# A graph layer and a routed feed-forward layer: node table of 64-row end, one normalisation with a ratio, scans and half-precision slot tables

### Which function is being tuned?

```python
def layer(x):
    x = x + gnn(layernorm(x), W, W_root, bias, edge_index, edge_type)
    return x + ffn(layernorm(x))          # ffn normalises its own input again

def gnn(x, W, W_root, bias, (src, dst), edge_type):      # 8 types
    seg = dst * 8 + edge_type
    mean = segment_sum(x[src], seg) / maximum(count(seg), 1)
    return relu(einsum('nri,rio->no', mean, W) + x @ W_root + bias)

def ffn(xt, Wr, br, ln_g, ln_b, W1, b1, W2, b2):          # 8 experts
    probs = softmax(xt @ Wr + br)
    top_p, top_idx = top_k(probs, 2)
    weights = top_p / top_p.sum()
    xn = (xt - mean(xt)) * rsqrt(var(xt) + 1e-5)
    xe = xn * ln_g[e] + ln_b[e]
    y = gelu(xe @ W1[e] + b1[e], exact) @ W2[e] + b2[e]
    return sum over the two experts of weights * y
```

### What was edited?

The DRAM node table and its last store have 64 rows for the last tile instead of 53 (the 11 more are never gathered). Stage B reads the ring slot as `need % RING` from one register load and no longer loads a second table; its weight staging lies in `x_first`, and x's first group is loaded into it within stage B. Stages C and D are one block. The node is normalised once: std and the inverse for both normalisations come from one variance (the second variance is v/(v+eps)), ScalarE writes `xn` directly, the logits of the turned `xn` are multiplied by `stretch`. The next group's root is taken between evictions. The choice runs over tiles 0 to 19 and then 20 to 24. The step-wise scans are `tensor_tensor_scan`; the integer shifts are additions of a large number; the rank matmuls are in half precision. The slot tables hold node numbers as half-precision halves (ScalarE multiplies, GpSimd no longer does); the weights go instead as 8 columns of their own into `xn_table`, whose rows grow from 256 to 264 numbers. The load of `b2_rows` moves from stage C to the start of stage E, and stage E copies each slot's weight out of the gathered rows.

```diff
+    TABLE_LAST = -(-LAST // 16) * 16
-    y_table = nc.dram_tensor("y_table", (N * R, D), F32).ap()
+    y_table = nc.dram_tensor("y_table", (((NT - 1) * P + TABLE_LAST) * R, D), F32).ap()
-    xn_table = nc.dram_tensor("xn_table", (NT * P, D), F32).ap()
+    xn_table = nc.dram_tensor("xn_table", (NT * P, D + NX), F32).ap()
...
                         sp.dma_start(y_last[:, 2 * q * D:2 * (q + 1) * D],
-                                     ystage[0:LAST, (NT - 1) % 2, 2 * q:2 * (q + 1), :].rearrange("p r d -> p (r d)")
+                                     ystage[0:TABLE_LAST, (NT - 1) % 2, 2 * q:2 * (q + 1), :].rearrange("p r d -> p (r d)")
                                      ).then_inc(y_stored[(NT - 1) % 2], 16)
...
+        x_first = sb("x_first", [P, TG, D], F32)
...
-            wstage = [sb(f"wstage{k}", [P, HALF_H], F32, s3) for k in range(2)]
+            x_first_f = x_first[:].rearrange("p t d -> p (t d)")
+            wstage = [x_first_f[:, k * HALF_H:(k + 1) * HALF_H] for k in range(2)]
...
-                            out=gathered[:, t % RING, :], out_offset=None, in_=y_table[:, :],
+                            out=gathered[:, (t + 1) % RING, :], out_offset=None, in_=y_table[:, :],
...
+                    act.wait_ge(w_lo, PIECES)
+                    act.dma_start(x_first[:], row_group(0, TG, x)).then_inc(x_first_loaded, 16)
...
-                                  gathered[:, ds(slot[p % UNROLL], 1), :].rearrange("p a d -> p (a d)"),
+                                  gathered[:, ds(need[p % UNROLL] % RING, 1), :].rearrange("p a d -> p (a d)"),
...
-                    load(0)
                     load(1)
-                    sp.dma_start(b2_rows[:], a["L0_ffn_b2"].partition_broadcast(P)).then_inc(b2_loaded, 16)
+                    load(2)
...
+                    sp.wait_ge(gate_ready, 1)
+                    sp.dma_start(row_group(0, NT, xn_table)[:, :, D:D + NX], gate).then_inc(gate_stored, 16)
                     sp.wait_ge(x1_stored, 16 * (NG + 1))
+                    sp.wait_ge(xn_stored[0], 16 * ((NG + 1) // 2))
+                    sp.wait_ge(xn_stored[1], 16 * (NG // 2))
+                    sp.wait_ge(gate_stored, 16)
...                  (ScalarE)
+                    root(0)
+                    for g in range(NG):
+                        act.wait_ge(shift_ready, g + 1)
+                        wait_from_first(act, xn_stored[g % 2], 16 * (g // 2))
+                        normalize(g, 0)
+                        for t in range(1, TG):
+                            normalize(g, t)
+                            keep(g, t - 1)
+                            if t == TG - 2 and g + 1 < NG:
+                                root(g + 1)
+                        keep(g, TG - 1)
                     act.wait_ge(gap_ready, 1)
                     nc.scalar.activation(ratio[:], gap[:], ACT.Exp).then_inc(ratio_ready, 1)
+                    for u in range(2 * NG):
+                        act.wait_ge(tile_hots, u + 1)
+                        wait_from_first(act, hots_used, u - 1)
+                        for t in range(TG):
+                            no = u // 2 * TG + t
+                            ins = nc.scalar.activation(slot_hot[:, u % 2, t, 1, :], slot_hot[:, u % 2, t, 0, :], ACT.Copy,
+                                                       scale=tok_c[:, no:no + 1])
+                        ins.then_inc(token_hots, 1)
...                  (TensorE)
+                    turn(0)
+                    for n in range(NT):
+                        if n + 1 < NT:
+                            turn(n + 1)
+                        pe.wait_ge(kept, n + 1)
+                        bank, at = divmod(n, EARLY_T)
+                        for c in range(KC):
+                            mm = pe.matmul(p_logit[bank][:, at * NX:(at + 1) * NX], xn_t[:, n % 4, c * P:(c + 1) * P],
+                                           wr[:, c, :], start=(c == 0), stop=(c == KC - 1))
+                        mm.then_inc(tile_logit, 1)
...                  (VectorE)
+                    residual(0)
+                    moments(0)
+                    for g in range(NG):
+                        if g + 1 < NG:
+                            residual(g + 1)
+                        roots(g)
+                        if g + 1 < NG:
+                            moments(g + 1)
+                    dve.wait_ge(iotas_ready, 5)
+                    logits_of(0, 0, EARLY_T)
+                    link(dve, choose(0, EARLY_T))
+                    logits_of(1, EARLY_T, NT)
+                    choose(EARLY_T, NT).then_inc(chosen_ready, 1)
...
+                    link(dve, V.tensor_tensor_scan(scan[:].rearrange("p e t -> p (e t)"), not_first[:].rearrange("p e t -> p (e t)"),
+                                                   p_tot[:, 0:flat], 0.0, ALU.mult, ALU.add))
...
-                        V.tensor_tensor(tile_hot[:, k, :, :], iota_slot[:].unsqueeze(1).to_broadcast([P, TG, ST]),
+                        V.tensor_tensor(slot_hot[:, k, :, 0, :], iota_slot[:].unsqueeze(1).to_broadcast([P, TG, ST]),
...
-                        V.tensor_tensor(tile_vals[:, k, :, 1, :], tile_hot[:, k, :, :],
-                                        wk[:, k, tiles].unsqueeze(2).to_broadcast([P, TG, ST]), ALU.mult).then_inc(weight_vals, 1)
...                  (stage E)
+                @block.sync
+                def _(sp):
+                    sp.dma_start(b2_rows[:], a["L0_ffn_b2"].partition_broadcast(P)).then_inc(b2_loaded, 16)
...
+                            V.tensor_copy(gate_now[:, s % 4:s % 4 + 1], rows[:, par, ds(expert + D, 1)]).then_inc(gate_kept, 1)
...
-                            V.tensor_scalar(y[:, par, :], y0[:], slot_w[:, ds(s, 1)], None, ALU.mult).then_inc(y_ready, 1)
+                            V.tensor_scalar(y[:, par, :], y0[:], gate_now[:, s % 4:s % 4 + 1], None, ALU.mult).then_inc(y_ready, 1)
```

More of the change, by code:

```diff
@@ L704, in build, with row_group @@
         w2 = sb("w2", [P, 2 * NX, HC // 2, 2, D], F16)
+        TG = 5
+        NG = NT // TG
+        assert NT == TG * NG and NG % 2 == 1 and NG >= 3
+        def row_group(t, n, ap):
+            return ap[ds(t * P, n * P), :].rearrange("(t p) d -> p t d", p=P)
+        x_first = sb("x_first", [P, TG, D], F32)
+        x_in_loaded, x_first_loaded = [sem("x_in_loaded0"), sem("x_in_loaded1")], sem("x_first_loaded")
         with ExitStack() as s3:
@@ L775, in tiles_of @@
                     def tiles_of(p):
-                        need = nc.values_load_multi_w_load_instructions(
+                        return nc.values_load_multi_w_load_instructions(
                             tile_need[0:1, p:p + UNROLL], engines=(ENG.PE,), min_val=0, max_val=ET,
                             skip_runtime_bounds_check_because="a tile's number and one")[1]
[L779 to L782, removed]
                     tiles_needed = pe.alloc_register("tiles_needed")
@@ L786, in _ @@
                         if p % UNROLL == 0:
-                            need, slot = tiles_of(p)
+                            need = tiles_of(p)
                         pe.wait_ge(hots_weighed, p + 1)
@@ L836, in build, with arr @@
         slot_add = sb("slot_add", [P, ST], F32)
-        slot_w = sb("slot_w", [P, ST], F32)
         tile_expert = sb("tile_expert", [P, ST], I32)
-        b2_rows = sb("b2_rows", [P, NX, D], F32)
         b2_loaded = sem("b2_loaded")
[L841 to L847, removed]
-        with ExitStack() as s4:
[L851 to L862, removed]
+        with ExitStack() as s4:
+            def arr(name, shape, dt=F32):
+                return sb(name, [P] + list(shape), dt, s4)
+            x_in = arr("x_in", [2, TG, D])
+            xn = arr("xn", [2, TG, D])
+            xn_t = arr("xn_t", [4, D])
+            stats, mv = arr("stats4", [TG, 6]), arr("mv4", [2, TG, 2])
+            var_eps, std, rstd = (arr(n, [2, 2, TG]) for n in ("var_eps4", "std4", "rstd4"))
+            shift, stretch = arr("shift", [2, TG]), arr("stretch", [NT])
+            iota_e, iota_slot, trash = arr("iota_e", [NX]), arr("iota_slot", [ST]), arr("trash", [1])
+            later_h, ones_h = arr("later_h", [P], F16), arr("ones_h", [P], F16)
+            not_first = arr("not_first", [NX, NT])
+            valid, far, tok_c = (arr(n, [NT]) for n in ("valid", "far", "tok_c"))
+            hot_k = x_first_f[:, 0:2 * NT * NX].rearrange("p (k t e) -> p k t e", k=2, e=NX)
+            top = [arr(f"top{k}", [NT]) for k in range(2)]
+            rest, both, gate = (x_first_f[:, (2 + n) * NT * NX:(3 + n) * NT * NX].rearrange("p (t e) -> p t e", e=NX) for n in range(3))
+            assert 5 * NT * NX <= TG * D
+            which, gap, ratio, one_more = (arr(n, [NT]) for n in ("which", "gap", "ratio", "one_more"))
+            wk = arr("wk", [2, NT])
+            chosen = arr("chosen", [NX, NT], F16)
+            rounded, tiles_f, end_e, begin_e = (arr(n, [NX]) for n in ("rounded", "tiles_f", "end_e", "begin_e"))
+            where = arr("where", [2, NT])
```

(127 more changed lines are left out.)

219 lines of the change are left out of this document (59 added, 160 removed).

### Where does the old version spend its time?

How to read it: one execution, slowest core, us unless ns; L and a number is a source line. 1 busy time by engine, 2 the same in 40 slices (tenths; PEclk the granted TensorE clock), 3 DMA queues, 4 the chain that set the end, 5 groups by cost and what they waited for, 6 DMA issues and landing times. The chain is left out here.

```text
span 1155.9 us, 21255 instructions
## 1 busy us (share of the span) xinstructions
PE 880.6 (76%) x5619; PEld 591.8 (51%) x5619; DVE 729.5 (63%) x1869; ACT 352.6 (31%) x1036; POOL 545.1 (47%) x537
## 2 busy tenths in 40 slices
PE   5899993676667577676667773735899997999994
PEld 2455541443434344344444442634688786787783
DVE  5687763566666666657666655767466664666662
ACT  3233220001101101101100001730576774676672
POOL 1000000777777777777777772004244443344442
PEclk9899996656666866667777777558899998999997
DMA  6544442444544444444443335510132332223331
GB/s 213 203 165 164 166 176 75 130 139 146 148 142 146 141 148 146 136 145 145 148 132 104 105 106 185 181 48 5 30 51 49 49 52 43 38 50 51 49 51 19
DMA packets 68433, 127.71 MB, mean 110 GB/s; under 512 B 10906, under 2 KB 43442, under 8 KB 68198
## 3 DMA queue, kind: packets, MB, share of 16 engines
q0 software_dynamic: 29520, 65.96, 23.2%
q1 hardware_dynamic: 24790, 43.42, 10.2%
q10 hardware_dynamic: 14016, 16.97, 4.8%
HBM read 86.57 MB, written 39.75 MB: 109 GB/s over the span
## 5 line engine op out<-in xcount | busy, mean ns | idle before, releaser
L749 POOL DMA_INDIRECT gathered<-y_table,row_idx x391 | 384.3, 983 | 313.3 <-POOLq L225 194.5
L792 PE MATMUL p_sum<-gathered,hot_w 128*128 x830 | 347.7, 571 | 175.0 <-SPq L740 155.1
L792 PEld LDWEIGHTS p_sum<-gathered,hot_w 128*128 128x128 f32 x830 | 209.1, 277 | 313.6 <-issue 283.5
L814 DVE TENSOR_TENSOR acc<-p_sum,acc 128x256 f32 x415 | 176.0, 424 | 186.5 <-PE p_sum L792 182.8
L1292 PE MATMUL p_h<-xe_h,w1h 128*128 128x128 f16 x896 | 175.9, 222 | 10.8 <-issue 6.9
L1292 PE MATMUL p_h<-xe_h,w1l 128*128 128x128 f16 x896 | 175.9, 221 | 0.0
L1292 PE MATMUL p_h<-xe_l,w1h 128*128 128x128 f16 x896 | 175.8, 222 | 0.0
L1303 PE MATMUL p_y<-w,h_h 128*128 x448 | 172.8, 386 | 2.5 <-DVE h_l L1364 2.5
L802 DVE TENSOR_SCALAR hot_w<-iota_row,dst_rel,weight 128x128 f32<-128x128 f32 x415 | 150.6, 364 | 15.7 <-PEq L225 15.7
L1253 ACT ACTIVATE h<-p_h,params 128x128 f32<-128x128 f32 x448 | 127.8, 368 | 99.4 <-PE p_h L1292 99.4
L337 PE MATMUL p_y<-wgh,xt 128*128 128x512 f16 x400 | 130.5, 388 | 7.1 <-DVE xt L481 4.4
(11 more groups left out here) (235 smaller groups left out, 927.3 us busy)
## 6 DMA issues: line engine op xcount, KB each, us to landing
y_table<-ystage SPq DMA_DIRECT2D x48, 512.0 KB, 2.6
wstage<-in_L_ffn_W ACTq DMA_DIRECT2D x64, 256.0 KB, 2.9
gathered<-y_table,row_idx POOLq DMA_INDIRECT x391, 2.8
out<-acc SPq DMA_DIRECT2D x5, 640.0 KB
xn_table<-xn SPq DMA_DIRECT2D x5, 640.0 KB, 3.2
x_in<-in_x SPq DMA_DIRECT2D x4, 640.0 KB, 5.1
wg<-in_L_gnn_W SPq DMA_DIRECT2D x8, 256.0 KB, 6.3
xs<-in_x SPq DMA_DIRECT2D x1, 1280.0 KB
```

Of the source, the lines that this page charges most:

```text
L749: pool.indirect_dma_start(out=gathered[:, t % RING, :], out_offset=None, in_=y_table[:, :], in_offset=bass.IndirectOffsetOnAxis(ap=row_idx ...
L792: pe.matmul(p_sum[p % SUMS][:, 0:D], hot_w[:, p % HOTS, :], gathered[:, ds(slot[p % UNROLL], 1), :].rearrange("p a d -> p (a d)"), start=T ...
L814: V.tensor_tensor(here, p_sum[p % SUMS][:, 0:D], here, ALU.add).then_inc(added, 1)
```

### How long did it take before?

| | |
|---|---|
| median of 3 runs | 1155.29 us (1155.19 to 1157.49) |
| the profiled execution | 1157.65 us, its span 1155.9 us |
| busy share over the span: TensorE, VectorE, ScalarE, GpSimd | 76%, 63%, 31%, 47% |
| gather of edge rows, GpSimd | 391 issues, 983 ns each, 384.3 us |
| DMA queue of SyncE and ScalarE issues from 182 to 197 us | 25 to 29 GB/s in nearly every slice |
| granted TensorE clock (of full speed): 0 to 180 us; 725 to 760 us; 760 to 800 us; 860 to 1100 us | 0.98; 0.50; 0.64; 0.98 |
| TensorE busy in the same stretches | 160.29 of 180; 25.96 of 35; 16.14 of 40; 232.87 of 240 us |

### What did the forecast say?

The gather stage runs at GpSimd's pace and the expert stage at TensorE's, both unchanged, so cuts ahead of or between them show in full. Savings 12 + 12 + 10 + 4 - 3 = 35 us gave 1120 us, range 1108 to 1131.

### Faster or slower?

New time over old: 0.9602, so faster.

The changed kernel takes 1110.38 us (median of 4 runs, 1108.6 to 1111.4) against 1156.26 us before (1155.19 to 1157.49): ratio 0.9602, 95% interval 0.9585 to 0.9618, or 45.9 us less. The forecast was 1120 us. The profiled execution of after took 1111.24 us, its span is 1109.5 us.

A forecast was written before the change was run, and what follows sets the result against it.

The forecast's parts named there:

- The table's end: Boundary before edge gathers: 53-row stores use one DMA engine; 64 rows spread over all 16, so gathers start 12 us sooner.
- The node stage: Between gathers and experts: x's first group already there, one ScalarE pass instead of two, no second root on path; 12 us saved.
- the TensorE term: Node stage: what remains is TensorE at 1.55 us per tile at the half clock, 39 us, after some 7 us start.
- Choice and ranking: Last logits to slot loop: only a 5-tile choice left (3 us off), scans, half-precision ranks, fewer steps about 7; 10 us saved.
- The slot loop: Slot-table loop of 21.6 us: VectorE loses 0.9 of its 1.9 us per unit; 4 us saved in all.
- the penalties: Slot loop: ScalarE's five multiplies and the two-buffer round trip hold 1.35 us per unit; gate 2 us, expert numbers 1.7 us inside.
- What is given back: 3200 weight pieces of 32 bytes must land before the block ends, and b2's load meets the first gathers; 3 us lost.
- The rival: Expert gathers: small weight pieces and 264-number rows make 56 slots wait 0.8 us each; 10 us slower, 1165 us; chance of slower 0.02.
- The expert stage: After the slot tables: runs at TensorE's pace and was expected not to change in length.

### Why was the prediction right, and where it fell short?

The forecast of 1120 us (1108 to 1131) held the measured 1110.38 us, near its lower end. Its direction and its main terms were right. Its sum of 35 us saved was 11 short of the 45.9 measured: by the marks of the two traces its terms came to 43.4 us instead of 35, and the other 2.5 us lie in stages whose length varies from execution to execution by more than that.

**The main cause.** Two things make up nearly all of the 45.9 us. First, 12.7 us: the last rows of the node table go to DRAM through sixteen DMA engines instead of one, and the gathers of edge rows wait for them. The kernel before with only its table given 64 rows took 1142.4 us, 13.6 less than before; the changed kernel with 53 rows again took 1122.81 us, 12.4 more than with 64. Second, 32.3 us between the gathers and the finished slot tables, a chain that everything behind it waits for: the node stage (x added, normalisation, router logits) gave 16.0 us, the choice and ranking of experts 10.3, and the loop that builds the slot tables 6.0. Both show in full because the gather stage between them (507.9 us before, 508.3 after) and the expert stage behind (346.3 and 343.0) keep their length, within what they vary by between executions. For the 12.7 us and for some 11 of the node stage's 16.0 single edits show the cause; the rest is read from the two traces.

**The table's end, forecast 12 us, measured 12.7: right, mechanism too.** The forecast read 25 to 29 GB/s between the last store and the first gather as one DMA engine. A run with 58 rows settles it: the first gather came at 192.13 us, between 199.51 with 53 rows and 186.37 with 64, and the queue moved 43 GB/s instead of 25, with 12.8% of the 16 engines' time instead of 6.5%. Two engines are 12.5% and one is 6.25%: 58 = 2 x 29 allows two, 53 is a prime and allows one. The Trainium skill, in "DMA: Bandwidth & Descriptors", section "Why a DMA increments its semaphore by 16 and not by 1", says that the DMA "picks the largest k ≤ 16 that divides both of those dim sizes", and gives 127 partitions as a case of one engine; the three row counts agree.

**The node stage, forecast 12 us, measured 16.0: the mechanism right, the TensorE term mis-sized.** The forecast took what remains as TensorE's work, divided the busy time of the turning and logit matmuls by 25 and had 1.55 us a tile at the half clock, 39 us in all, behind a start of 7 us. The clock did stay there (0.55, then 0.50 granted), but the entries overlap: a turn starts at 713.96 us and its neighbour's logits at 714.42, before the turn's 0.67 us are over, and inside a group the turns follow one another in 1.18 us (712.78 to 713.96). From the first turn (703.25) to the last logits (735.17) are 31.9 us instead of 39. The same pitch, 1.17 us, could be read in the trace of before between neighbouring turns (721.62 and 722.79), but there a group of five tiles took 9.19 us; after, 6.35. The start took 8.6 us, not 7.

By the marks the 16.0 us are 2.2 in the start (the first turn comes 10.8 us into the stage before, 8.6 after), 12.0 in the first four of the five groups, and 1.7 in the last.

- The start: x's first group, now loaded during the gathers, lets VectorE begin 3.4 us earlier (1.1 us into the stage instead of 4.4). 1.1 us of that is lost again, since VectorE now adds x for the second group before it goes on with the first group's root. With x's first group loaded at the stage's start again, and nothing else changed, the stage is 3.9 us longer, VectorE waiting 4.25 us for it.
- The groups: with the next group's root behind the evictions instead of among them the stage is 6.2 us longer, and TensorE's waits between groups grow from 1.2 to 7.4 us. With a second-moment pass on ScalarE put in again it is 3.0 us longer. So the place of the root is worth more than the pass that was removed.

These runs edit the changed kernel, and their sizes need not be the same in the kernel before. Some 4.5 of the 13.7 us that the groups gave (a second root and VectorE's own pass over `xn` among it) were not isolated.

**Choice and ranking, forecast 10 us, measured 10.3: right, from the two traces.** VectorE's choice for tiles 0 to 19 runs under TensorE's last group and ends at 735.64 us, 0.5 us after TensorE's last logits; only 5 tiles of it, the scans and the short rank matmuls remain. From the last logits to the end of the choice are 6.5 us before and 3.2 after (3.3 saved, forecast 3), from there to the slot loop 12.3 and 5.2 (7.0 saved, forecast 7). This is mostly VectorE's serial chain, and no run took it apart.

**The slot loop, forecast 4 us, measured 6.0: the penalties mis-sized.** The forecast held the pitch at 1.35 us per unit (ten units of five multiplies) and counted 2 us for the weights' arithmetic and 1.7 us for the expert numbers on top. The later units have a pitch of 1.25 us (ScalarE's 45 multiplies took 11.24 us, 0.25 each), and the expert numbers run on VectorE (758.41 to 760.13 us) while ScalarE and TensorE finish the last unit, so they cost almost nothing. The weights' arithmetic does show: the first unit takes 2.84 us (744.50 to 747.34), 1.6 more than the others. No run tried these one by one.

**What is given back, forecast 3 us, measured 1.6: one cause was none.** The 3200 pieces of 32 bytes for the weights, which the forecast feared for the end of the block, were issued at 747.45 us and landed 3.8 us later, long before the loop's end at 760.05. The other, the load of b2 (1024 KB) beside the first gathers, fits what shows: 6.5 us from the slot result to the first expert tile instead of 4.9, and 6.1 to 6.6 in the five variants. 1.3 of the 1.6 us lie between the first gather's issue and the first tile (4.1 us instead of 2.8); the first gathers landed 3.6 us after their issue instead of 2.8. Rows of 264 numbers are not the reason, since later gathers land as fast as before. A run without b2's load there was not made.

**The rival did not come.** The way to a slower end was that small weight pieces and longer rows make each slot's gather late. The gathers landed in 2.8 us at the median, before and after, and behind the first slot TensorE waited for no gather after (0.2 us in all before).

**The expert stage, forecast no change, 3.3 us shorter in this trace: not shown to be a gain of the change.** Five variants with the same expert stage as the changed kernel took 343.8 to 347.6 us in it, the kernel before with 64 rows 346.7. In the traces of before and after the difference lies where TensorE's clock comes back: the stretch of 10 us after the stage's first has 0.85 of the clock and 103 matmuls before, 1.00 and 118 after; the one after the stall in the middle of the stage 0.83 and 102 before, 1.00 and 122 after.

### What carries over to other kernels?

Look at the row count of every DMA that someone waits for: here a last tile of 53 rows, a prime number, went through one engine at some 25 GB/s, 58 rows through two at 43 GB/s, and padding to 64, the next multiple of 16, was worth 12.7 us for three lines although it moves more bytes. Before shortening a pass in a pipeline over short groups, look first for the scalar chain that stands open between groups: taking the next root two evictions earlier gave 6.2 us, more than the 3.0 of a whole pass taken off ScalarE. And take an engine's pace from the starts of neighbouring entries rather than from summed busy times, which overlap: 1.18 us against 1.55 on TensorE, 1.30 against 1.47 on ScalarE.

### What did the hardware show that was not expected?

- The gather stage has the same code in the changed kernel and its variants and yet took 503.9 to 508.3 us (507.9 and 510.8 in two traces of the old code), and the expert stage 343.0 to 347.6 us, while the stretch from node stage to slot loop repeated within 0.01 us. A difference of less than some 4 us between two single traces has to be placed in the stage that was edited before it is believed. The kernel with the late root was 8.4 us slower by the medians, about 11 by the ratios to before on either chip, and 6.2 in its stage.
- In the slot loop the granted clock was 0.88 before, with 14.68 us of full-precision matmuls in 21.57 us, and 0.50 after, with 6.48 us of half-precision ones in 15.55 us. It cost nothing there, since five matmuls took 0.65 us of a pitch of 1.25. The expert stage then starts at the half clock, but was no slower for it in these two traces: its first 10 us have 0.72 of the clock, against 0.67 before.
- 3216 DMA packets under 512 bytes moved in about 2 us (54 to 57 GB/s, 70 to 80% of the 16 engines busy), so many small pieces spread over the engines were cheap where 53 large rows on one engine were not.
